# Splitting, turning and projecting ahead of the main loop in both feed-forward stages

## The chip, the cores and the metric

The kernel runs on all 8 cores of one Trainium2 chip, two cores to each of the 4 sequences of the batch. Each core works alone: there is no exchange between cores. The time is the device time of the slowest core, in microseconds.

The engines of a core are TensorE (PE in the profile, PEld its weight loads), VectorE (DVE), ScalarE (ACT), GpSimd (POOL) and SyncE (SP), which here only issues transfers. They run side by side and wait for each other by semaphores.

## The reference, cut to what matters

```python
def ffn(hidden_states, gate_w, gate_bias, We_gate, We_up, We_down, Ws_gate, Ws_up, Ws_down):
    # H = 128, E = 64 experts, F = 64, K = 8, G = 8 groups, TG = 4, SCALE = 2.5
    scores = jax.nn.sigmoid(x @ gate_w.T)
    sc = scores + gate_bias[None, :]
    group_scores = top_k(sc.reshape(T, G, E // G), 2)[0].sum(-1)
    # keep the TG best groups, mask the rest, take the K best experts of a token
    tw = take_along_axis(scores, tidx, axis=1)
    tw = tw / (tw.sum(-1, keepdims=True) + 1e-20) * SCALE
    w_dense = zeros((T, E)).at[arange(T)[:, None], tidx].add(tw)
    for e in range(E):                       # a scan in the reference
        y += w_dense[:, e, None] * ((silu(x @ We_gate[e]) * (x @ We_up[e])) @ We_down[e])
    return y + silu(x @ Ws_gate) * (x @ Ws_up) @ Ws_down

x = x + 0.5 * ffn(layernorm(x), ...)         # 4 x 1024 tokens of 128
x = x + attention(layernorm(x), ...)         # 16 heads of 64, rotary positions
x = x + 0.5 * ffn(layernorm(x), ...)
```

All is f32. Every expert is computed for every token, and the routing weight of a token that did not choose the expert is zero.

## The kernel before

**Stages.** `macaron` (L1335) runs three stages on each core: `ffn_stage` for all 1024 tokens of the core's sequence (stage 1, because the attention needs all of them), `attention_stage`, and `ffn_stage` for the core's own 512 tokens (stage 2). Between stages all engines meet.

**Precision.** A product of two f32 operands is made of three passes in a reduced format: high by high, low by high, high by low (`split_product`, L501). So each operand has a high half, which ACT writes as a copy into that format, and a low half, which the DVE or POOL gets by subtracting. The weights' low halves (`w_lo`) are made once, in stage 1 (`split` is true), and kept for stage 2.

**Steps.** Experts are taken in 32 pairs, with a shared expert ahead of them (pair -1). Tokens go in blocks of 512: `subs` is 2 in stage 1 and 1 in stage 2. Step k is pair k // subs - 1 and block k % subs, 66 steps in stage 1 and 33 in stage 2. A step has `gate(k)` and `up(k)` (3 matmuls of 512 columns each), for an expert `route(k)` (1 matmul, which spreads the routing weights of the pair over 128 partitions by means of `select` and `cw`), then ACT's silu, the DVE's products with the routing weight and with the up result (`hidden`), the split of h into `h_hi` (ACT, `high_half`) and `h_lo` (DVE or POOL, `low_half`), and `down` (3 matmuls, summed up over all steps). From pair `routed` on the weights come from a table in DRAM by DMA (`cw_wide`) and the step has no route.

**Kept steps.** The routing weights are there late: logits, sigmoid, a long chain of small DVE instructions that picks the groups and experts (L425 to L465, semaphore `picked`), then `tmp` (L473, semaphore `cw_ready`), its turning on TensorE (`transposes`, `cwt_done`), and the split of the turned weights into `cw` (ACT L351, DVE L478, `cwt_evac`) beside a plain copy `cw_t` (ACT L353, `cw_copied`) that goes to DRAM. Meanwhile the first `loose` steps (10 in stage 1, 9 in stage 2) are projected without a weight: ACT puts silu(gate) and up into the arena (`kept_sg`, `kept_up`, L338 and L340), and POOL multiplies them (`product`, L272). Then the main loop takes steps in the `order` 0 to subs + 1, followed by new and kept ones in turns: in stage 1 0, 1, 2, 3, 10, 4, 11, 5, 12, 6, ...; in stage 2 0, 1, 2, 9, 3, 10, 4, 11, 5, .... A down is issued `LAG` = 3 places behind its gate (L573 to L583).

**Buffers and waits.** gate and up have two PSUM banks each, so gate(k) waits until the evacuations of step k - 2 are made (L519 to L523). Routes have two banks as well: a route waits for `h_done` of the route two before it (L531). The routing weights are turned in the banks of the logits, which are those of the routes. `h`, `h_hi` and `h_lo` are rings of 4.

**Queues around the change.** Each engine takes its instructions strictly in the order in which the code issues them:

- SP: x (stage 1 only), constants, pairs 0 and 1, `twice`, the further pairs as slots come free (8 slots in stage 1, 12 in stage 2), then the store of `cw_t` and the loads of `cw_wide`.
- ACT: x_hi, the high half of pair 0 (`split_high`, L311), the sigmoids of the logits, then the kept steps with the other splits between them, `select` (L347), `cw`, `cw_t`, then the main loop.
- POOL: constants, the low halves of pairs 0 to `split_before` - 1 (`split_low`, L265; stage 1 only), a wait for `picked`, products of the first `subs` steps, more low halves, more products, then the main loop's low halves and products in turns.
- TensorE: transposes of x, logits, all kept gates and ups, the turning, and the main loop.

## Time and profile before

| | us |
|---|---|
| median of 3 runs | 519.75 (518.64 to 520.11) |
| the profiled execution | 518.55 |
| its span on the slowest core (core 0), first to last instruction | 516.7 |
| spans of the other cores | 513.5 to 515.5 |
| mean granted TensorE clock, core 0 | 0.959 |

| engine | busy us | share |
|---|---|---|
| TensorE, matmuls | 467.2 | 90% |
| DVE | 364.8 | 71% |
| ACT | 289.7 | 56% |
| POOL | 262.1 | 51% |

On core 0 stage 1 goes from 0 to about 175 us, the attention to 419, stage 2 to the end. Times below are counted from the span's start. A busy time says how long an engine had an instruction in work; the idle time in brackets behind a row of the timeline is what its engine stood before that instruction, with the instruction that released it. Matmuls are pipelined: the distance between two starts is the price of one, not its own duration.

### The profile page before, as it was taken

The numbers are of one execution on the slowest core, as the hardware profiler recorded it, in microseconds if no ns is written. First come the engines' busy times: TensorE is split into PE (matmuls) and PEld (weight loads), VectorE is DVE, ScalarE is ACT, GpSimd is POOL, SyncE is SP. The second block draws the span as 40 slices with busy tenths as digits, with TensorE's granted clock in tenths as the row PEclk, the third lists the DMA queues.
The fourth block names the chain that finished last, engine by engine and source line by source line (L and its number), as shares of the span: only waits on it lengthen the run. The fifth ranks groups of instructions, "written<-read, shape, count | busy, mean of one in ns | idle before, by whom it ended". The sixth has DMA issues, their size and how long they took to land. (4 is left out here: it accounts for less than half of the span.)

```text
span 516.7 us, 7108 instructions; the slowest of 8 cores (513.5 to 516.7 us)
## 1 busy us (share of the span) xinstructions
PE 467.2 (90%) x2200; PEld 303.4 (59%) x2200; DVE 364.8 (71%) x611; ACT 289.7 (56%) x473; POOL 262.1 (51%) x191
## 2 busy tenths in 40 slices
PE   0987999999999489899999999999999939799995
PEld 0865788888888265554444444444445428588883
DVE  4586887777777677888787878787751276377663
ACT  2594666666665445646565555555443227857772
POOL 1238856666664321165666656647371201366663
PEclk9997999999999989899999999999999966799999
DMA  6007356666447101111140313111110135098610
GB/s 190 19 28 175 100 141 187 164 183 169 125 127 217 27 1 41 37 36 43 30 73 21 73 31 63 42 46 39 21 22 1 21 73 179 13 237 232 156 41 22
DMA packets 30645, 44.51 MB, mean 86 GB/s; under 512 B 9168, under 2 KB 20560, under 8 KB 30480
## 3 DMA queue, kind: packets, MB, share of 16 engines
q1 hardware_dynamic: 30608, 44.06, 33.4%
q8 instruction: 18, 0.29, 0.2%
q14 instruction: 19, 0.16, 0.1%
HBM read 37.83 MB, written 0.68 MB: 75 GB/s over the span
## 5 line engine op out<-in xcount | busy, mean ns | idle before, releaser
L278 POOL TENSOR_TENSOR ffn_h_lo<-ffn_h,ffn_h_hi 128x512 fp32r<-128x512 f32 x62 | 80.1, 1292 | 65.0 <-ACT ffn_h_hi L334 65.0
L938 ACT ACTIVATE arena<-attn_st 128x1024 f32<-128x1024 f32 x64 | 65.5, 1023 | 59.0 <-PE attn_st L1262 57.5
L1061 DVE TENSOR_REDUCE attn_mx<-attn_max 128x2 f32<-128x1024 f32 x60 | 73.2, 1220 | 33.6 <-PE attn_max L1228 33.5
L502 PE MATMUL ffn_bank<-ffn_x_hi,ffn_w_hi 128*128 128x512 f32 x192 | 77.7, 405 | 0.0
L503 PE MATMUL ffn_bank<-ffn_x_hi,w_lo 128*128 128x512 f32 x192 | 77.5, 404 | 0.0
L504 PE MATMUL ffn_bank<-ffn_x_lo,ffn_w_hi 128*128 128x512 f32 x192 | 76.4, 398 | 0.0
L419 DVE TENSOR_TENSOR ffn_sgc<-ffn_bank,ffn_cw_wide 128x512 f32<-128x512 f32 x72 | 49.7, 691 | 32.6 <-ACT ffn_bank L361 31.9
L361 ACT ACTIVATE ffn_bank<-ffn_bank 128x512 f32<-128x512 f32 x72 | 41.9, 582 | 50.0 <-PE ffn_bank L504 49.8
L334 ACT ACTIVATE ffn_h_hi<-ffn_h 128x512 fp32r<-128x512 f32 x96 | 60.1, 626 | 17.1 <-DVE ffn_h L422 11.8
L1272 PE MATMUL attn_o_ps<-arena,attn_vp 128*64 128x512 f32 x256 | 69.0, 618 | 0.1
L856 POOL TENSOR_TENSOR arena<-arena 128x1024 f32<-128x1024 f32 x22 | 58.4, 2654 | 11.0 <-ACT arena L938 10.6
L422 DVE TENSOR_TENSOR ffn_h<-ffn_sgc,ffn_bank 128x512 f32<-128x512 f32 x80 | 55.0, 687 | 2.9 <-PE ffn_bank L504 0.2
L265 POOL TENSOR_TENSOR w_lo<-ffn_raw,ffn_w_hi 128x384 fp32r<-128x384 f32 x32 | 33.7, 1059 | 22.8 <-ACT ffn_w_hi L311 22.8
L504 PEld LDWEIGHTS ffn_bank<-ffn_x_lo,ffn_w_hi 128*128 128x128 f32 x192 | 37.5, 195 | 9.0
L845 POOL TENSOR_TENSOR arena<-arena 128x512 f32<-128x512 f32 x21 | 32.2, 1535 | 20.5 <-DMA arena<-arena 20.4
L502 PEld LDWEIGHTS ffn_bank<-ffn_x_hi,ffn_w_hi 128*128 128x128 f32 x192 | 37.3, 194 | 8.7
L503 PEld LDWEIGHTS ffn_bank<-ffn_x_hi,w_lo 128*128 128x128 f32 x192 | 37.1, 193 | 8.2
L502 PE MATMUL ffn_bank<-ffn_h_hi,ffn_w_hi 128*128 128x512 f32 x96 | 38.7, 403 | 3.1 <-POOL ffn_h_lo L278 3.1
L853 POOL TENSOR_TENSOR arena<-arena 128x1024 f32<-128x1024 f32 x8 | 19.1, 2381 | 41.8 <-PE attn_misc L1284 39.3
L503 PE MATMUL ffn_bank<-ffn_h_hi,w_lo 128*128 128x512 f32 x96 | 38.4, 400 | 0.0
L504 PE MATMUL ffn_bank<-ffn_h_lo,ffn_w_hi 128*128 128x512 f32 x96 | 37.8, 393 | 0.0
L1254 PEld LDWEIGHTS attn_st<-attn_q_hi,attn_k_hi 64*128 64x128 f32 x128 | 12.1, 185 | 42.6 <-issue 22.8
(225 smaller groups left out, 859.7 us busy)
## 6 DMA issues: line engine op xcount, KB each, us to landing
ffn_cw_wide<-routing SPq DMA_DIRECT2D x72, 256.0 KB, 4.2
ffn_raw<-in_w_pairs SPq DMA_DIRECT2D x64, 192.0 KB, 5.6
arena<-arena SPq DMA_DIRECT2D x84, 64.0 KB, 2.0
attn_rden<-softmax_sums SPq DMA_DIRECT2D x14, 128.0 KB, 3.2
arena<-in_rope SPq DMA_DIRECT2D x1, 1024.0 KB, 8.6
attn_w_raw<-in_w_kq SPq DMA_DIRECT2D x7, 128.0 KB, 2.7
x_sb<-in_x SPq DMA_DIRECT2D x2, 256.0 KB, 3.9
arena<-in_w_v SPq DMA_DIRECT2D x1, 512.0 KB, 8.9
```

Of the source, the lines that this page charges most:

```text
L278: nc.gpsimd.tensor_tensor(h_lo[:, i % H_RING, :], h[:, i % H_RING, :], h_hi[:, i % H_RING, :].bitcast(F32), ALU.subtract).then_inc(lo_done, 1)
L334: nc.scalar.activation(h_hi[:, i % H_RING, :], src, ACT.Copy).then_inc(hi_done, 1)
L361: nc.scalar.activation(dst, gate_ps[k % 2][:], ACT.Silu).then_inc(silu_done, 1)
L419: nc.vector.tensor_tensor(sgc[:, b, :], silu, factor, ALU.mult).then_inc(t_done, 1)
L422: nc.vector.tensor_tensor(h[:, i % H_RING, :], sgc[:, b, :], up_ps[b][:], ALU.mult).then_inc(h_done, 1)
L502: nc.tensor.matmul(out, hi, mov_hi, start=first, stop=False, **kw)
L503: nc.tensor.matmul(out, lo, mov_hi, start=False, stop=False, **kw)
L504: return nc.tensor.matmul(out, hi, mov_lo, start=False, stop=last, **kw)
L856: nc.gpsimd.tensor_tensor(acc_p[:], acc_p[:], slot(U, kb), ALU.add).then_inc(sum_pool, 1)
L938: nc.scalar.activation(p[:, g % RING, :, :], st[:], ACT.Exp, scale=HD ** -0.5).then_inc(exp_done, 1)
L1061: nc.vector.tensor_reduce(mx[:, qt, :, kh], max_out(U, n)[:], AX.X, ALU.max).then_inc(max_read, 1)
L1272: last = nc.tensor.matmul(o_ps[i * HD:(i + 1) * HD, :], vp[:, kb, at:at + HD], p[:, g % RING, i, :], start=(kb == 0), stop=(kb == KB - 1))
```

## The change

In both feed-forward stages:

- SP issues the transfer of `twice` ahead of all pairs instead of behind pair 1.
- ACT makes `select` right after x_hi, splits 2 (stage 1: 4) pairs ahead of the scores instead of 1, and the rest up to 5 pairs right behind the first scores. Before, 4 pairs in stage 1 and 2 in stage 2 were split up to the first kept step's end; the later splits stay where they are, less those that are made by then.
- POOL splits 5 low halves ahead of the products instead of 4 (stage 1), then waits for `cw_ready` (both blocks) instead of `picked`, then makes the products of subs + 3 kept steps in a row and only then the low halves of the pairs that follow.
- TensorE turns the routing weights ahead of kept step 9 (stage 2: 6) instead of behind the last kept step, and ACT copies the turned weights ahead of that step's evacuations. Ahead of step 11 (stage 2: 8) TensorE issues the first two routes.
- TensorE projects the two first new steps (gate and up of 10 and 11; stage 2: 9 and 10) behind the kept ones, ahead of the first down. In the main loop their gates and ups are gone, and the downs and routes of the first places stand alone.

No computation is added or left out.

```diff
@@ ffn_stage
+SPLIT_EARLY = (5, 5)
+SPLIT_FIRST = (2, 4)
+NEW_EARLY = 2
+SPREAD_FROM, ROUTE_FROM = (6, 9), (8, 11)
...
-        split_before = max(AHEAD, pair_of(loose - 1) + 1) if split else AHEAD
+        split_before = SPLIT_EARLY[subs - 1]
+        split_first = SPLIT_FIRST[subs - 1]
+        turn_at, route_at = SPREAD_FROM[subs - 1], ROUTE_FROM[subs - 1]
@@ sync
             sp.dma_start(sh_raw[:], dram["w_shared"]).then_inc(const_in, 16)
+            sp.dma_start(twice[:], dram["twice"]).then_inc(twice_in, 16)
...
-                if n == 1:
-                    sp.dma_start(twice[:], dram["twice"]).then_inc(twice_in, 16)
@@ gpsimd
             for n in range(split_before):
                 split_low(n)
-            pool.wait_ge(picked, 1)
-            for k in range(subs):
+            pool.wait_ge(cw_ready, subs)
+            for k in range(subs + LOOSE_FIRST + 1):
                 product(k)
             for k in range(loose):
                 for n in splits_at(k):
                     split_low(n)
-            for k in range(subs, subs + LOOSE_FIRST + 1):
-                product(k)
@@ scalar
-            split_high(0)
+            act.wait_ge(twice_in, 16)
+            nc.scalar.activation(select[:], twice[:, 0:2 * routed].unsqueeze(2).broadcast_to([P, 2 * routed, F]),
+                                 ACT.Copy).then_inc(selected, 1)
+            for n in range(split_first):
+                split_high(n)
             for g in range(subs):
                 act.wait_ge(logits_done, g + 1)
                 nc.scalar.activation(scores[:, BLOCK * g:BLOCK * (g + 1), :].rearrange("p n e -> p (n e)"),
                                      logit_ps[g][:, 0:BLOCK * E], ACT.Sigmoid).then_inc(scores_done, 1)
+                if g == 0:
+                    for n in range(split_first, split_before):
+                        split_high(n)
...
+            def copy_weights():
+
+                for g in range(subs):
+                    act.wait_ge(cwt_done, g + 1)
+                    nc.scalar.activation(cw[:, cols_of(g)], logit_ps[g][:], ACT.Copy).then_inc(cwt_hi, 1)
+                for g in range(subs):
+                    nc.scalar.activation(cw_t[:, cols_of(g)], logit_ps[g][0:E, :], ACT.Copy).then_inc(cw_copied, 1)
+
             for k in range(loose):
+                if k == turn_at:
+                    copy_weights()
...
-                if k == 0:
-                    for n in range(1, split_before):
-                        split_high(n)
@@ tensor
-            for k in range(loose):
+            for k in range(loose + NEW_EARLY):
+                if k == turn_at:
+                    pe.wait_ge(scores_done, subs)
+                    for g in range(subs):
+                        pe.wait_ge(cw_ready, g + 1)
+                        transposes(logit_ps, tmp, g, cwt_done)
+                if k == route_at:
+                    pe.wait_ge(cwt_evac, subs)
+                    pe.wait_ge(cw_copied, subs)
+                    pe.wait_ge(selected, 1)
+                    for n in range(subs, subs + LOOSE_FIRST):
+                        route(order[n])
                 gate(k)
                 up(k)
...
             for i in range(steps + LAG):
                 if i < steps:
                     k = order[i]
-                    if k >= loose:
+                    if k >= loose + NEW_EARLY:
                         gate(k)
-                    if k in choice_of:
+                    if k in choice_of and i >= subs + LOOSE_FIRST:
                         route(k)
-                    if k >= loose:
+                    if k >= loose + NEW_EARLY:
                         up(k)
```

The lines that the tensor and scalar engines lost behind the kept steps are those that stand above in the kept steps.

## Rows read from the trace of the kernel before

**Rows 1.** Table by stretches, TensorE: length, busy, clock, DMA share, GB/s.
```profile
35.95:40.95 5.00, 1.96 (x12) 1.00 0.14 33
...
42.30:48.90 6.60, 5.36 (x13) 0.51 0.79 198
...
60.00:170.00 110.00, 109.50 (x475) 1.00 0.58 154
```
**Rows 2.** Timeline, TensorE, first opening: start, duration, instruction, idle time before it.
```profile
24.79 0.46 PE L502 MATMUL ffn_bank<-ffn_x_hi,ffn_w_hi 128*128 128x512 f32 x1
...
34.56 0.40 PE L502 MATMUL ffn_bank<-ffn_x_hi,ffn_w_hi 128*128 128x512 f32 x1
...
37.26 0.65 PE L498 MATMUL ffn_bank<-ident,ffn_tmp 128*128 128x128 f32 x4 [0.71 <-DVE ffn_tmp L473]
39.60 0.70 PE L532 MATMUL ffn_bank<-ffn_cw,ffn_select 128*128 128x512 f32 x2 [1.69 <-DVE ffn_cw L478]
40.95 0.47 PE L502 MATMUL ffn_bank<-ffn_h_hi,ffn_sh_hi 128*128 128x512 f32 x1 [0.64 <-DVE ffn_h_lo L398]
...
44.19 0.80 PE L532 MATMUL ffn_bank<-ffn_cw,ffn_select 128*128 128x512 f32 x1 [1.24 <-DVE ffn_h L415]
...
52.20 0.40 PE L502 MATMUL ffn_bank<-ffn_x_hi,ffn_w_hi 128*128 128x512 f32 x1
```
**Rows 3.** Timeline, DVE, first opening.
```profile
23.45 0.23 DVE L434 TENSOR_TENSOR ffn_top<-ffn_top 128x64 f32<-128x64 f32 x1
...
25.65 0.94 DVE L438 TENSOR_TENSOR ffn_gs<-ffn_top,ffn_low 128x64 f32<-128x64 f32 x1
...
34.82 2.38 DVE L473 TENSOR_TENSOR ffn_tmp<-ffn_pick,ffn_wsum 128x512 f32<-128x512 f32 x2
...
40.05 2.16 DVE L398 TENSOR_TENSOR ffn_h_lo<-arena,ffn_h_hi 128x512 fp32r<-128x512 f32 x2 [0.76 <-ACT ffn_h_hi L334]
```
**Rows 4.** Timeline, TensorE, second opening.
```profile
439.90 0.40 PE L502 MATMUL ffn_bank<-ffn_x_hi,ffn_w_hi 128*128 128x512 f32 x1
...
448.13 1.21 PE L532 MATMUL ffn_bank<-ffn_cw,ffn_select 128*128 128x512 f32 x2 [3.16 <-DVE ffn_cw L478]
...
456.39 0.43 PE L532 MATMUL ffn_bank<-ffn_cw,ffn_select 128*128 128x512 f32 x1
...
457.44 0.43 PE L502 MATMUL ffn_bank<-ffn_x_hi,ffn_w_hi 128*128 128x512 f32 x1
```
**Rows 5.** Timelines, DVE and ACT, second opening.
```profile
438.01 0.69 DVE L473 TENSOR_TENSOR ffn_tmp<-ffn_pick,ffn_wsum 128x512 f32<-128x512 f32 x1
...
445.39 1.47 ACT L347 ACTIVATE ffn_select<-ffn_twice 128x1536 fp32r<-128x1536 f32 x1
```
**Rows 6.** Table by stretches, stage 2, all engines; the 0.81 and 1.00 are the clock.
```profile
451.60:457.60 6.00, 6.00 (x24) 4.97 (x24) 4.41 (x8) 3.38 (x7) 2.53 (x2) 0.81 0.82 193
457.60:508.70 51.10, 51.10 (x220) 40.82 (x218) 36.43 (x54) 35.16 (x67) 33.06 (x26) 1.00 0.57 147
```
**Rows 7.** Timeline, ACT, first opening.
```profile
17.19 0.38 ACT L322 ACTIVATE ffn_scores<-ffn_bank 128x256 f32<-128x256 f32 x1 [2.27 <-PE ffn_bank L559]
...
22.96 1.34 ACT L311 ACTIVATE ffn_w_hi<-ffn_raw 128x384 fp32r<-128x384 f32 x3
...
36.64 0.83 ACT L347 ACTIVATE ffn_select<-ffn_twice 128x768 fp32r<-128x768 f32 x1
37.37 1.17 ACT L351 ACTIVATE ffn_cw<-ffn_bank 128x512 fp32r<-128x512 f32 x2
38.44 1.06 ACT L353 ACTIVATE ffn_cw_t<-ffn_bank 64x512 f32<-64x512 f32 x2
```
**Rows 8.** Groups by line, POOL, 34 to 64: busy us, mean ns, idle before.
```profile
L278 POOL TENSOR_TENSOR ffn_h_lo<-ffn_h,ffn_h_hi 128x512 fp32r<-128x512 f32 x4 | 5.2, 1291 | 3.6 <-ACT ffn_h_hi L334 3.6
```
**Rows 9.** Timeline, POOL, first opening.
```profile
23.55 2.96 POOL L265 TENSOR_TENSOR w_lo<-ffn_raw,ffn_w_hi 128x384 fp32r<-128x384 f32 x3 [7.57 <-ACT ffn_w_hi L311]
34.86 3.47 POOL L272 TENSOR_TENSOR arena<-arena 128x512 f32<-128x512 f32 x2 [8.35 <-DVE ffn_wsum L465]
```

More of the change, by code:

```diff
@@ L560, in _ @@
                 last.then_inc(logits_done, 1)
-            for k in range(loose):
+            for k in range(loose + NEW_EARLY):
[10 more added lines that the diff above has]
+                        route(order[n])
                 gate(k)
                 up(k)
-            pe.wait_ge(scores_done, subs)
-            for g in range(subs):
-                pe.wait_ge(cw_ready, g + 1)
-                transposes(logit_ps, tmp, g, cwt_done)
-            pe.wait_ge(cwt_evac, subs)
-            pe.wait_ge(cw_copied, subs)
-            pe.wait_ge(selected, 1)
             for i in range(steps + LAG):
```

8 lines of the change are left out of this document (removed).

## The prediction

> **What bounds the kernel now.** I read the page's busy times first, where TensorE leads by far, and its slices, which are full but at the ends of the stages. The table by stretches then says what a microsecond is worth. In the steady part of the first feed-forward stage TensorE is busy 109.5 of 110 us at full clock, 475 matmuls [rows 1]: what leaves its queue or its waits ahead of that ends the kernel as much sooner. The opening of the stage is different. From 35.95 to 40.95 TensorE works 1.96 of 5 us, and from 42.3 to 48.9 it has a granted clock of 0.51, the 1.2 GHz level, 13 matmuls in 6.6 us [rows 1]. The timeline names what it stood for: 0.71 us for the weights of the choice (L473), 1.69 for their turned low half (L478), 0.64 for h_lo, 1.24 at a route for h: 4.28 us [rows 2], and L473 itself was slow, 2.38 us for two [rows 3]. The second opening has one wait of 3.16 us, again for L478, ahead of the routes at 448.13 [rows 4]; the DVE had its weights ready at 438.70 (438.01 and 0.69), over 5 us before the transposes that stand behind the last kept step, and ACT made select behind them, 1.47 us [rows 5]. After it come a half-rate piece and 6 us at a granted clock of 0.81 [rows 6].
>
> So the time lies in two handovers, from kept steps (k < loose) to the main loop. Call G1 the start of the first gate that both versions issue in the main loop: gate(12) at 52.20 in stage 1 [rows 2], gate(11) at 457.44 in stage 2 [rows 4]. Behind G1 the order is the same in both. The gain is how much earlier the two come.
>
> **The unit prices.** At full clock 42 matmuls start between 24.79 and 34.56 [rows 2]: 9.77/42 = 0.233 us each, so a gate with its up is 1.40, a down 0.70, a route 0.23. Four transposes are 0.65 [rows 2]. A 128x512 product on the DVE is 0.69 [rows 5], of which back to back some 0.62 until the next start; an ACT copy 0.59 (1.17 for two [rows 7]); h_lo on POOL 1.29 [rows 8].
>
> **Opening 1, part by part.** *Splits ahead, select ahead.* ACT gets select (0.73 us from its start at 36.64 to the next at 37.37) and three more splits (1.34 for three) into the 2.27 us that it idles ahead of the first scores at 17.19, and one split more behind them [rows 7]. 0.73 + 1.34 = 2.07: it fits, nothing moves, and select leaves the path. The DMA of twice goes ahead of pair 0 in SP's queue: each pair is issued one issue (some 0.5 us) later, against a first split now some 0.7 us later itself; cost 0. POOL then does its five low halves from about 15.7 to 20.6 (2.96 for three [rows 9]) and none at 23.55. This matters to the DVE: L435, L436 and L438, each like the L434 of 0.23 us, took 0.94 while POOL worked (the last of the three stands for them) [rows 3, 9]. Saved: 3 x 0.71 = 2.1; given back: up to 0.35, where the last low half overlaps L426. *POOL waits for cw_ready, not picked.* L473 took 2.38 for two, with POOL's product started beside it at 34.86 [rows 3, 9]; alone two are 1.30 (0.69 for one in stage 2 [rows 5], 0.61 for a second). Saved 1.1. So cw_ready(2) moves from 37.20 to 37.20 - 1.75 - 1.1 = 34.35. The new wait holds back on POOL the five products and what is behind them, the splits of pairs 5 and 6; the product of step 0 starts at 34.4, 0.5 earlier than now, and is wanted at 38.7.
>
> The Trainium skill, GPSIMD Engine Reference, section Specifications, says that GpSimd shares its SBUF interfaces with VectorE and that DVE instructions with two SBUF inputs contend. By that rule moving the low halves forward frees the DVE chain, as the 0.23 against 0.94 here says too; it also speaks against this change, since the five products in a row then stand beside the h_lo of steps 0 and 1. The priced rows hold that: those two took 2.16 [rows 3], and I keep 1.08 each.
>
> *Turning inside the kept steps.* TensorE reaches the transposes (now ahead of step 9) at 34.56 [rows 2], 0.2 us after cw_ready: no wait. 8 transposes 1.15, to 35.7; steps 9 and 10 to 38.5. ACT ends step 8 at 35.66 (select at 36.64 less about 0.98 for step 9's two), then copies: 1.17 + 1.06 [rows 7], in starts 2.0, to 37.7, which puts the silu of step 9 from 35.66 to 37.7 and its up copy to 38.7. On ACT's queue behind the copies only kept step 9 waits, and behind that TensorE's gate(11), due at 39.0: cover 0.3 us. cwt_evac is done at about 37.6, the routes at 38.5 don't wait. *Two new steps early* (10 and 11): gates and ups end at 40.4. So 4.28 us of idle are gone by here.
>
> *What is late next.* Now the DVE is. h_hi(0) at 38.7 to 39.3, h_lo(0) and (1) to 41.5 (2 x 1.08), then h(2) to 42.1, h(3) to 42.8, h_lo(2) to 43.6, step 10 (L419, L422) to 44.95, h_lo(3) to 45.6, h(4) to 46.2. TensorE has only downs (0.70) and routes (0.23) to do beside it, because it has done the gates already: down(0) 40.45 to 41.2, then waits for h(2) to 42.25 (1.05 us), down(1), route, down(2) with 0.25 waited, route of step 11 at 45.0 (0.65 waited), down(3) at 45.65 (0.4), down(4) at 46.95 behind POOL's 1.29 (0.35). G1 comes at 47.65. That is 52.20 - 47.65 = 4.55 earlier, with 2.7 us of new waits in smaller pieces. Each restart costs 0.07 (0.47 for the first matmul instead of 0.40), 5 of them 0.35 [rows 2]. The clock in this stretch the trace of before can't show: between 0 (stays at 2.4 GHz, as over 24.8 to 42) and 13 matmuls at 0.43 instead of 0.233 = 2.6 us. I take 0.45, near the lower end, since waits of up to 1.5 us in it swallow slow matmuls. **Opening 1: 4.55 - 0.35 - 0.45 = 3.75.**
>
> **Opening 2.** One block of tokens, w_lo is kept from stage 1, POOL has no splits, and the DVE chain ends at 438.70 as now [rows 5]. ACT makes select (1.47 [rows 5]) and two splits, 2.3 together, ahead of the scores, with some 0.8 us of cover, which a late twice would eat up. Three splits behind the scores push the silu of step 0 by 1.3 us, and gate(2) wants its up copy; cover 1 us, gone only if pair 4 lands a microsecond late. Transposes go in at step 6, at 439.90 [rows 4], to 440.5; then steps 6 and 7, two routes, steps 8, 9 and 10: 5 x 1.40 + 0.47 more, 447.95. ACT, copying at 440.8 to 441.8, keeps pace. Main loop: h_hi(0) 446.1, h_lo(0) 447.4, h(1) 448.0, h(2) 448.6, h_lo(1) 449.35, step 9 to 450.7, h_lo(2) 451.3, h(3) 451.9, POOL's low half of step 9 to 452.65. TensorE waits 0.3 + 0.6 + 0.3 + 0.4 and comes to G1 at 453.4, 4.04 earlier. Off: 4 restarts 0.3; and the 0.81 level, now over the 24 matmuls from 451.6 to 457.6 [rows 6], meets more matmuls: 0 to 1.0, I take 0.4. **Opening 2: 4.04 - 0.3 - 0.4 = 3.3.**
>
> Behind G1 nothing changes; the SP queue stores cw_t about 2 us earlier in stage 1 and 6 in stage 2, and TensorE comes 3.75 and 3.3 earlier: the loads keep their lead, cost 0. Sum 3.75 + 3.3 = 7.05. The profiled execution took 518.55 (span 516.7 and 1.85 around it): 511.5. The median, 519.75, is 1.2 above it: **512.7**.
>
> **Rivals.** *The clock falls again in both handovers* (0.2). For: in the new schedule TensorE still waits 2.7 of 6 us, much like the 4.3 before the fall at 42.3. Against: the pieces are short, and work stands between them. It costs the 2.6 us less the 0.45 taken, in opening 1, and some 1.5 in opening 2 (8 matmuls slow by 0.2 each): 512.7 + 3.6 = 516.3. *The DVE chain isn't relieved* (0.12): then cw_ready stays at 36.2 and TensorE stands 1.6 us before the transposes, with the same DVE work behind: 514.3. *The DVE keeps ahead* (0.06): h_lo at 0.69 and waits half as long, 2 us less: 510.7. *Nothing is gained*, the handover only moves its waits (0.02): 519.75. *The 0.81 level holds* (0.05), the case on the slower side. Its place is the dense stretch behind G1: denser matmuls on all cores set it off sooner and it doesn't go away. At it a matmul takes 0.262 (456.39 to 457.44 [rows 4], 4 starts), 0.029 more. In stage 2 alone, some 236 matmuls: 6.8 us, 519.5, no change; in stage 1 too, 540 more: 15.7 us, 535. It is slower from 7.05/0.029 = 243 matmuls on. Against it: 60 to 170 and 457.6 to 508.7 ran at 1.00 [rows 1, 6]. The Trainium skill, TensorE: Matmul & The Clock Gate, Part 1, tells of a limiter that takes a die to 13/16 when three cores run dense matmuls and keeps it there while the load lasts. By that rule this rival would be the rule; here the level shows and goes away under the same load, so it has a small chance.
>
> **How the numbers follow.** Forecast 0.55, rivals 0.2, 0.12, 0.06, 0.02, and 0.05 (0.02 of it near 519.5, 0.03 slower). The range, 509.5 to 516.5, takes in the first four. 0.3% is 1.6 us, about what a measurement of this kernel tells from no change: faster 0.93, same 0.04, slower 0.03.
>
> **What would show it.** L435, L436, L438 near 0.25 and L473 near 1.3; transposes and routes of both stages without an idle time ahead of them; POOL products from 34.4; then idle pieces of 0.3 to 1.1 us before downs and routes with h and h_lo of the DVE as releasers; gate(12) near 48.4 and gate(11) near 454 less the 3.75. It is wrong if a wait over 1.5 us stands ahead of the transposes, if gate(2) waits for ACT in stage 2, or if the granted clock behind G1 isn't 1.00.

## The result, and the profile after

The changed kernel took **513.07 us** (median of 4 runs, 512.20 to 514.17) against 519.93 for the kernel before on the same chip: a ratio of 0.9887, 95% interval 0.9857 to 0.9917. The forecast was 512.7, range 509.5 to 516.5. The profiled execution took 513.26 us, with a span of 511.5 on its slowest core, core 7; the one of before took 518.55.

```profile
core: us from the first to the last instruction, mean granted TensorE clock
...
core 7: 511.5 us, clock 0.962
```

TensorE is busy 466.8 us of 511.5. In its 40 slices, before and then after, the dips of the two openings are smaller (fourth slice 7 to 8, 35th 7 to 9). The four low ones that are left are the start, the two changes of stage and the end.

```profile
## 1 busy us (share of the span) xinstructions
PE 466.8 (91%) x2200; PEld 299.6 (59%) x2200; DVE 363.7 (71%) x611; ACT 290.5 (57%) x473; POOL 259.8 (51%) x191
```
```profile
PE   0987999999999489899999999999999939799995
```
```profile
PE   1998999999999389899999999999999948999995
```

**The first opening.** The timeline of TensorE, kernel after, core 7 (start, duration, instruction, idle time before it), answers to [rows 2]:

```profile
32.71 1.03 PE L507 MATMUL ffn_bank<-ident,ffn_tmp 128*128 128x128 f32 x8
...
36.37 0.63 PE L541 MATMUL ffn_bank<-ffn_cw,ffn_select 128*128 128x512 f32 x2
...
38.60 0.47 PE L511 MATMUL ffn_bank<-ffn_h_hi,ffn_sh_hi 128*128 128x512 f32 x1
...
40.92 0.50 PE L541 MATMUL ffn_bank<-ffn_cw,ffn_select 128*128 128x512 f32 x1 [1.40 <-DVE ffn_h L424]
...
42.68 0.54 PE L511 MATMUL ffn_bank<-ffn_h_hi,ffn_w_hi 128*128 128x512 f32 x1 [0.33 <-DVE ffn_h_lo L407]
43.02 0.63 PE L512 MATMUL ffn_bank<-ffn_h_hi,w_lo 128*128 128x512 f32 x1
...
47.18 0.39 PE L511 MATMUL ffn_bank<-ffn_x_hi,ffn_w_hi 128*128 128x512 f32 x1
```

The turning at 32.71 and the routes at 36.37 have no idle time in front. What is left stands behind the first down, and VectorE's h and h_lo release it. Of the other seven cores six have no idle time ahead of the turning either, and core 1 has 0.27 us. The 0.63 us at 43.02 is a matmul at the lower clock level: the table by stretches (length, busy, count, clock, DMA share, GB/s) shows half rate only between 42.3 and 46.5 in this opening behind the turning.

```profile
42.30:46.50 4.20, 3.85 (x10) 0.59 0.97 233
46.50:49.00 2.50, 2.50 (x12) 1.00 1.12 233
```

VectorE and GpSimd in the same stretch, timelines of core 7, to be read beside [rows 3, 9]:

```profile
22.52 0.23 DVE L444 TENSOR_TENSOR ffn_low<-ffn_low,ffn_top 128x64 f32<-128x64 f32 x1
...
31.50 1.29 DVE L482 TENSOR_TENSOR ffn_tmp<-ffn_pick,ffn_wsum 128x512 f32<-128x512 f32 x2
...
37.35 2.80 DVE L407 TENSOR_TENSOR ffn_h_lo<-arena,ffn_h_hi 128x512 fp32r<-128x512 f32 x2 [1.61 <-ACT ffn_h_hi L344]
```
```profile
14.36 4.83 POOL L270 TENSOR_TENSOR w_lo<-ffn_raw,ffn_w_hi 128x384 fp32r<-128x384 f32 x5 [0.91 <-ACT ffn_w_hi L314]
32.87 6.73 POOL L277 TENSOR_TENSOR arena<-arena 128x512 f32<-128x512 f32 x5 [13.68 <-ACT arena L358]
```

L444 is back at 0.23 and L482 takes 1.29, where its counterpart L473 took 2.38; the five products now lie beside h_lo(0) and (1), which take 2.80 instead of 2.16.

**Part by part.** A stretch means the same events on every core: opening 1 from the first gate of the shared expert to gate(12), opening 2 from the same gate of stage 2 to gate(11), "between" from the end of stage 1 (the first transpose of y_t) to the first logits of stage 2, that is the attention with its neighbours. Means over 8 cores of one profiled execution each, worked out from the starts in the timelines:

| stretch | before | after | difference |
|---|---|---|---|
| opening 1 | 31.89 (31.2 to 32.7) | 28.99 (28.6 to 29.5) | -2.90 |
| from gate(12) to the end of stage 1 | 121.23 | 121.68 | +0.45 |
| between | 252.53 (252.2 to 252.9) | 254.21 (252.2 to 256.1) | +1.68 |
| opening 2 | 28.24 (27.5 to 28.7) | 24.59 (24.0 to 25.1) | -3.65 |

The time ahead of the first gate of stage 1, where nothing but the order of loads and splits changed, scatters between 17.6 and 19.7 us over the cores of the two; its mean was 18.9 before and 18.3 after.

On core 0, whose trace the prediction used, opening 1 fell from 32.68 to 29.00, 3.68 us, and opening 2 from 28.63 to 24.69, 3.94 us: forecast were 3.75 and 3.3. What wasn't forecast is the 1.68 us in between, where no line was changed. Two rows of core 7 show it. The first is the attention's first turn of the negated maxima, after which the clock falls; the stretches behind it have 0.72 and 0.50. The second is the first logit of stage 2, which waits 2.47 us for its constants; on core 1 the same wait is 1.51.

```profile
208.69 0.66 PE L1251 MATMUL attn_misc<-ident,attn_neg 128*128 128x128 f32 x4 [1.95 <-DVE attn_neg L1083]
...
425.46 0.42 PE L566 MATMUL ffn_bank<-ffn_gw_hi,ffn_x_hi 128*128 128x64 f32 x1 [2.47 <-POOL ffn_gw_lo L262]
```
```profile
208.69:212.19 3.50, 3.43 (x17) 0.72 0.31 76
212.19:215.69 3.50, 3.50 (x13) 0.50 0.08 21
```
```profile
421.01 0.39 PE L566 MATMUL ffn_bank<-ffn_gw_hi,ffn_x_hi 128*128 128x64 f32 x1 [1.51 <-DVE ffn_x_lo L396]
```

**How the experiments are compared.** In many executions some cores, mostly in pairs, ran 8 to 54 us longer at a granted clock of 0.93 or less, whatever the kernel, and as the cores work alone I compare the mean span of the cores with a granted clock of at least 0.955. These are the counted cores below. Two cores of "splits late" lie just under that limit (514.2 and 514.9 us at 0.953 and 0.949); with them its difference would be -4.0. The kernel before has 514.35 (90 core spans), 514.26 (52) and 513.85 (84) on the three chips used. Differences below are to the kernel before on the same chip, with 95% intervals worked out from the scatter of the core spans, each taken as independent. The three stretches are means over the counted cores of a single profiled execution, 4 to 8 cores, so 0.3 us between two kernels there says little.

| kernel | opening 1 | opening 2 | between | mean core span against before |
|---|---|---|---|---|
| before | 31.9 | 28.2 | 252.5 | 0 |
| changed, once more | 29.0 | 24.7 | 252.8 | -5.27 ± 0.8 |
| stage 1 alone | 29.3 | 27.8 | 252.5 | -3.04 ± 0.6 |
| stage 2 alone | 31.4 | 24.4 | 253.6 | -3.24 ± 0.8 |
| no early new steps | 30.0 | 25.3 | 253.7 | -3.91 ± 0.6 |
| turned late | 28.9 | 24.6 | 253.7 | -4.55 ± 0.6 |
| splits late (stage 1) | 30.7 | 24.3 | 253.7 | -4.21 ± 0.7 |
| GpSimd waits for `picked` | 29.4 | 24.4 | 253.7 | -5.26 ± 0.6 |
| GpSimd steered by VectorE | 26.8 | 25.0 | 252.9 | -6.99 ± 0.6 |
| routing constants kept | 28.8 | 24.3 | 253.5 | -5.02 ± 0.6 |
| filled wait in the attention | 28.7 | 24.4 | 253.1 | -5.45 ± 0.5 |
| steered, kept, split held back | 27.0 | 24.5 | 252.5 | -8.10 ± 0.5 |

### The profile page after: what moved, and what is told of

Same layout as the page of the kernel before. It is cut to its first block and busy times, and to the rows that moved or that the text cites. A ratio compares the mean times of both kernels' runs of the same rounds, so it can differ in the third digit from the quotient of the medians.

```text
span 511.5 us, 7108 instructions; the slowest of 8 cores (507.6 to 511.5 us)
## 1 busy us (share of the span) xinstructions
PE 466.8 (91%) x2200; PEld 299.6 (59%) x2200; DVE 363.7 (71%) x611; ACT 290.5 (57%) x473; POOL 259.8 (51%) x191
## 5 line engine op out<-in xcount | busy, mean ns | idle before, releaser
L511 PE MATMUL ffn_bank<-ffn_x_hi,ffn_w_hi 128*128 128x512 f32 x192 | 76.6, 399 | 0.0
L512 PE MATMUL ffn_bank<-ffn_x_hi,w_lo 128*128 128x512 f32 x192 | 76.3, 397 | 0.0
L513 PE MATMUL ffn_bank<-ffn_x_lo,ffn_w_hi 128*128 128x512 f32 x192 | 75.3, 392 | 0.0
L858 POOL TENSOR_TENSOR arena<-arena 128x512 f32<-128x512 f32 x21 | 30.7, 1464 | 20.0 <-DMA arena<-arena 19.9
L277 POOL TENSOR_TENSOR arena<-arena 128x512 f32<-128x512 f32 x19 | 25.7, 1369 | 24.8 <-ACT arena L358 13.7
```

Of the source, the lines that this page charges most:

```text
L511: nc.tensor.matmul(out, hi, mov_hi, start=first, stop=False, **kw)
L512: nc.tensor.matmul(out, lo, mov_hi, start=False, stop=False, **kw)
L513: return nc.tensor.matmul(out, hi, mov_lo, start=False, stop=last, **kw)
```

## The experiments

**One stage at a time.** The edit makes the change depend on the stage: `NEW_ORDER` is (False, True) for stage 1 alone (its first entry is stage 2) and (True, False) for stage 2 alone, and each changed place asks for it, as here:

```diff
+        new = NEW_ORDER[subs - 1]
+        new_early = NEW_EARLY if new else 0
...
-            for k in range(loose + NEW_EARLY):
-                if k == turn_at:
+            for k in range(loose + new_early):
+                if new and k == turn_at:
```

> The change in the first stage alone; the second stage opens as in the kernel before. Theory (each opening has its own gain, and the two add): from the first shared gate to gate(12) 29.0 us where the kernel before takes 31.9 (mean of the cores), the second stage's opening stays at 28.2; with nothing else moved the time is 519.9 - 2.9 = 517.0, range 515.5 to 518.0. In the kernel after, the stretch between the stages (attention) was 1.7 us longer on average than before. If that is due to the new first opening (the work behind it runs at other moments), it shows here too and the time is 518.7. If it is chance of the execution, the stretch is 252.5 as often as 254.2, and it comes in other cores. Rival (the openings do not add, as the slower core of a handover sets the end): 518.5 to 519.9.

> The change in the second stage alone; the first stage opens as in the kernel before. Theory: the second stage's opening takes 24.6 us where the kernel before takes 28.2, everything ahead of it is as before: 519.9 - 3.65 = 516.25, range 515.3 to 517.3. Its matmuls at the level between full and half rate (granted clock 0.81), 8 to 29 on every core before, are gone, since the pauses at the end of the opening are gone. Rival (that level follows from the work of the whole kernel and not from the pauses): it stays, and the gain is 3.65 less some 1 us, so 517.2. If the longer attention of the kernel after comes from the new first opening, it is 252.5 here.

Measured: -3.04 and -3.24, together -6.28 ± 1.0, against -5.27 ± 0.8 for both. The openings are those of the full change to 0.3 in the changed stage, and those of before to 0.5 in the other. So each opening has its own gain, and the rival (no adding up) falls for the openings; for the whole, the sum and the pair differ by 1.0 ± 1.3, which leaves it open. The stretch in between is 252.5 with stage 1 alone and 253.6 with stage 2 alone; in the second, two of six counted cores carry the excess. So the new first opening isn't needed for it.

The 0.81 level, which 8 to 29 matmuls of opening 2 had on every core of the kernel before (they start 0.262 apart), doesn't follow the edit. In that one profile it also stood in opening 1, on cores 4 to 7 for 6.1 to 7.5 us. With stage 1 alone the second opening is that of before, and the level is all but gone from it on all 8 cores (half rate stands there, 7 to 13 matmuls); with stage 2 alone the first opening is that of before, and it has no such level either. So it came with the execution or the chip, and what sets it off stays open. The two unchanged openings are also shorter here, 31.4 and 27.8 against 31.9 and 28.2. Against these the change is worth about 2.1 to 2.4 us in opening 1 and 3.1 to 3.4 in opening 2, less than the 2.90 and 3.65 above.

**The same kernel once more.**

> The changed kernel once more, for the spread. If the longer attention (mean of the cores 254.2 against 252.5) is chance, its cores here differ from those of the first profile: core 7 had 2.4 us from a spell at half rate at the attention's first turns and about 1 us from late constants of the second stage. A repetition without these is at 511; with them at 513. If it is systematic, the mean of the cores is again 254 and the time 513.1.

The four counted cores of the profiled execution have 253.0, 252.8, 252.5 and 252.6 in between: the extra 1.68 us isn't a fixed cost of the change. Over the first nine kernels with the new second opening, the first logit waited over 1.95 us on 21 of 72 cores (1.3 us above the usual 1.50 on average, so 0.4 us per core), over the two with the old one (before, stage 1 alone) on 1 of 16. It is never both cores of a pair. These counts are from all cores' timelines. With so few cores of the old opening, and cores of a pair not independent, this hints at an effect of the new one and doesn't show it; a cause isn't shown either.

**Without the early new steps.**

```diff
-NEW_EARLY = 2
-SPREAD_FROM, ROUTE_FROM = (6, 9), (8, 11)
+NEW_EARLY = 0
+SPREAD_FROM, ROUTE_FROM = (6, 9), (8, 10)
...
-            for k in range(loose + NEW_EARLY):
+            for k in range(loose + 1):
...
-                gate(k)
-                up(k)
+                if k < loose:
+                    gate(k)
+                    up(k)
```

> The changed kernel without its early new steps: gate and up of the first two steps with new weights are projected only in the main loop, as before; splits, routing transposes and products stay as changed. Theory: in the first opening VectorE is the bound at the end (it reaches the first kept step's half late), so the pause of TensorE that two gate and up pairs (4 x 3 matmuls of 512 columns, some 2.6 us of work) now fill comes back, and with it a spell of half rate: 1.5 to 3 us slower than the changed kernel in the first stage. In the second stage two pairs likewise fill some 2.6 us of the wait for the routing weights, of which the kernel after has 1.06 us of pauses left: 1 to 2.5 us slower there. Sum 515.5 to 518 against 513.1. Rival (the early steps only move work, and the splits and the transposes bring the gain): within 0.5 us of the changed kernel.

The wait comes back ahead of the first down, 2.50 us on core 4, and 2.36 us at a route in stage 2 (its timeline):

```profile
37.67 0.77 PE L511 MATMUL ffn_bank<-ffn_h_hi,ffn_sh_hi 128*128 128x512 f32 x1 [2.50 <-DVE ffn_h_lo L407]
...
441.79 0.50 PE L541 MATMUL ffn_bank<-ffn_cw,ffn_select 128*128 128x512 f32 x1 [2.36 <-DVE ffn_h L424]
```

But the openings lengthen by 1.0 and 0.6 us alone: 1.36 ± 0.8 for the whole, a little over half of the least expected (2.4). A wait that returns as one piece replaces several small ones, and the gates that weren't done early are work to do beside VectorE later. I had priced the piece and not what it replaces. The spell of half rate expected in the first opening is there on seven of eight cores.

**Turned late.** The turning goes back behind all kept steps; the early steps stay, behind it.

```diff
-        turn_at, route_at = SPREAD_FROM[subs - 1], ROUTE_FROM[subs - 1]
+        turn_at, route_at = loose, loose + 1
...
+            copy_weights()
             for i, k in enumerate(order):
                 if k >= loose:
```

> The changed kernel with the routing weights turned behind all kept steps, as before, instead of ahead of the last one (first stage) or the last three (second stage); the early new steps lie behind the turning, splits and products as changed. Figures are means over the cores. Theory (what the change gains in the second opening comes from turning early: the chain turning, ScalarE's copies, VectorE's subtraction, shared expert's half is then covered by three kept steps): second opening 26 to 27 us against 24.6, since the two early steps cover only some 2.8 us of what was a 4 us chain; first opening, which moves by one kept step, 29.1 to 30. The whole 1.5 to 3 us slower than the changed kernel, 510.6 to 512. Rival (the early new steps alone cover the chain, wherever the turning stands): both openings within 0.4 us of the changed kernel, 509.2. Together with the kernel without early steps (second opening 25.3) it says how the second opening's 3.65 us are shared out.

The theory falls, and the rival holds: both openings are those of the changed kernel, 28.9 and 24.6. The chain of turning, copies and subtraction costs one wait of 0.48 us (core 1):

```profile
441.09 0.73 PE L542 MATMUL ffn_bank<-ffn_cw,ffn_select 128*128 128x512 f32 x2 [0.48 <-DVE ffn_cw L488]
...
445.50 0.50 PE L542 MATMUL ffn_bank<-ffn_cw,ffn_select 128*128 128x512 f32 x1 [0.29 <-DVE ffn_h L432]
```

So for opening 2: neither edit 27.8 (stage 1 alone, which also lacks the select and splits ahead), turning early alone 25.3, early steps alone 24.6, both 24.6. The two cover the same wait; either brings most of it, and they don't add. Select, `twice` and the splits ahead are in all of these but the first, and what they are worth in opening 2 wasn't taken apart.

**Splits late.** In stage 1, ScalarE's splits of four weights go back behind the first kept step.

```diff
-SPLIT_FIRST = (2, 4)
+SPLIT_FIRST = (2, 1)
...
-                if g == 0:
+                if g == 0 and subs == 1:
                     for n in range(split_first, split_before):
                         split_high(n)
...
+                if k == 0 and subs == 2:
+                    for n in range(split_first, split_before):
+                        split_high(n)
```

> The changed kernel with the first stage's weight splits of ScalarE back behind the first kept step, where they were; the second stage and all other parts as changed. Figures are means over the cores. Theory (the early splits free ScalarE and GpSimd at the handover: GpSimd takes the low parts behind the splits, so with late splits its five 4.8 us subtractions again lie beside VectorE's selection): VectorE's routing chain is some 2 to 3 us later, opening 1 30.5 to 32 us against 29.1, the whole 1.4 to 2.9 us slower than the changed kernel. Rival (the order of waits on VectorE and the early steps bring the gain, the splits are beside the point): opening 29.1 to 29.6, the whole within 0.5 us.

GpSimd's low halves are late with them and lie beside the selection again, and a 64-column instruction of VectorE takes 0.95 instead of 0.23. GpSimd, then VectorE, core 1:

```profile
23.64 3.94 POOL L270 TENSOR_TENSOR w_lo<-ffn_raw,ffn_w_hi 128x384 fp32r<-128x384 f32 x4 [6.83 <-ACT ffn_w_hi L314]
```
```profile
23.54 0.23 DVE L446 TENSOR_TENSOR ffn_top<-ffn_top 128x64 f32<-128x64 f32 x1
23.80 0.95 DVE L447 TENSOR_TENSOR ffn_low<-ffn_low,ffn_top 128x64 f32<-128x64 f32 x1
```

Opening 1 is 30.7, 1.7 us longer than the 29.0 of the changed kernel, in the range expected (30.5 to 32); the whole 1.1 ± 1.1 slower, under the 1.4 to 2.9 expected. Of what opening 1 gains this is the largest part found.

**GpSimd waits for `picked` again.**

```diff
-            pool.wait_ge(cw_ready, subs)
+            pool.wait_ge(picked, 1)
```

> The changed kernel with one wait of GpSimd put back: its products of the kept steps wait for the picked experts again, as before, and no longer for the finished routing weights, so they run beside VectorE's last routing instructions. All else is the changed kernel. Figures are means over the cores. Theory (part of the first opening's gain is that VectorE's chain is no longer slowed by GpSimd's products): VectorE's two routing-weight products take 2.4 us each again instead of 1.3, the routing weights come 1 to 2 us later, and VectorE, which sets the end of the opening, ends later by that less what the products gain by starting earlier: opening 1 in 29.5 to 30.8 us against 29.1, the whole 0.4 to 1.7 us slower. Rival (what GpSimd takes from VectorE it gives back by being ahead later, so the sum is the same): opening 29.1, within 0.3 us. Rival 2 (the products ahead are worth more than the slower chain): 28 to 28.8, faster by 0.3 to 1 us.

```profile
31.82 2.40 DVE L482 TENSOR_TENSOR ffn_tmp<-ffn_pick,ffn_wsum 128x512 f32<-128x512 f32 x2
34.92 1.38 DVE L487 TENSOR_TENSOR ffn_cw<-ffn_bank,ffn_cw 64x512 fp32r<-64x512 f32 x2 [0.70 <-ACT ffn_cw L350]
38.03 3.04 DVE L407 TENSOR_TENSOR ffn_h_lo<-arena,ffn_h_hi 128x512 fp32r<-128x512 f32 x2 [1.74 <-ACT ffn_h_hi L344]
```

The collision is there as expected, 2.40 us instead of 1.29 (VectorE, core 1). But VectorE's next wait shrinks from 1.65 (core 7 of the changed kernel) to 0.70, opening 1 is 29.4 against 29.0, and the whole is the same within 1.0 us, -5.26. The first rival fits best: of the 1.1 us that the prediction put down as saved by this wait, 0.4 at the most can be seen in the opening and nothing in the whole.

**GpSimd steered by VectorE.** In stage 1 five low halves are done early, two more and products 0 and 1 during the search for the 4 groups and 8 experts, and the other products from cw_ready on.

```diff
-SPLIT_EARLY = (5, 5)
+SPLIT_EARLY = (5, 7)
...
+            pool.wait_ge(dve_seq, 19)
+            for n in range(first_lows, split_before):
+                split_low(n)
+            pool.wait_ge(dve_seq, 25)
+            for k in range(2):
+                product(k)
             pool.wait_ge(cw_ready, subs)
-            for k in range(subs + LOOSE_FIRST + 1):
+            for k in range(2, subs + LOOSE_FIRST + 1):
                 product(k)
```

> A step beyond the change, first stage only: GpSimd's heavy work is steered by VectorE's progress. Two more weights are split early; their low parts are taken during VectorE's selection search, which reads little, products 0 and 1 run then, and the others wait for the routing weights as now. Theory (VectorE's two low halves of 2.80 us each, which were forecast at 2.16 and are slowed by GpSimd beside them, set the end of the opening): the low halves come down to 1.3 to 2.2 us each, the opening gets 1.0 to 1.4 us shorter, 27.8 to 28.1 against 29.1, and the whole the same. Rival (the low halves are slowed by something else, or the selection search is now slowed by as much): opening 28.8 to 29.8, no gain.

The 2.80 us in the theory above stands for the two low halves together, not for each. Opening 1 takes 26.8 us, 2.2 less than the changed kernel, where 1.0 to 1.4 were expected, and the whole gains another 1.7 (-6.99 against -5.27). GpSimd, then VectorE, core 4:

```profile
24.19 2.00 POOL L270 TENSOR_TENSOR w_lo<-ffn_raw,ffn_w_hi 128x384 fp32r<-128x384 f32 x2 [4.15 <-DVE ffn_gs L454]
27.46 2.55 POOL L277 TENSOR_TENSOR arena<-arena 128x512 f32<-128x512 f32 x2 [1.27 <-DVE ffn_sc L470]
33.72 3.80 POOL L277 TENSOR_TENSOR arena<-arena 128x512 f32<-128x512 f32 x3 [3.71 <-DVE ffn_tmp L489]
```
```profile
28.64 0.21 DVE L475 MATCH_REPLACE8 ffn_pick<-ffn_best,ffn_sc 128x64 f32<-128x64 f32 x1
...
38.28 1.30 DVE L414 TENSOR_TENSOR ffn_h_lo<-arena,ffn_h_hi 128x512 fp32r<-128x512 f32 x2 [1.61 <-ACT ffn_h_hi L351]
39.61 1.28 DVE L431 TENSOR_TENSOR ffn_h<-arena,ffn_bank 128x512 f32<-128x512 f32 x2
```

The two h_lo fall from 2.80 to 1.30. The products at 27.46 take 1.28 each beside the search, and the search keeps its 0.21 per MATCH_REPLACE8: here the two don't hinder each other. TensorE's longest wait behind the first down is then 0.60, and its waits there add up to 0.9 us on every core instead of 1.7 to 2.8. So what bounded the changed kernel's first opening was GpSimd in VectorE's way. The edit moves two low halves and two products at once; what each is worth wasn't taken apart.

The edit isn't confined to stage 1, as its expectation has it: its waits and the two early products stand in stage 2 too. There the opening became 0.3 to 0.4 us longer, and the rows say why. The two products outlast the search, the next instruction of VectorE takes 1.39 us instead of 0.42, and TensorE waits ahead of the turning. VectorE, then TensorE, core 0:

```profile
429.71 1.39 DVE L477 SCALAR_TENSOR_TENSOR ffn_pick<-ffn_pick,ffn_scores 128x256 f32<-128x256 f32 x1
```
```profile
433.05 0.63 PE L514 MATMUL ffn_bank<-ident,ffn_tmp 128*128 128x128 f32 x4 [0.78 <-DVE ffn_tmp L489]
```

So the last kernel steers stage 1 alone.

**Routing constants kept.** `gw_hi`, `gw_lo`, the bias and `twice` stay from stage 1; stage 2 loads only the shared expert's weights.

```diff
+            if split:
+                sp.dma_start(gate_w[:], dram["gate_w"]).then_inc(const_in, 16)
+                sp.dma_start(gate_bias[:], dram["gate_bias"].partition_broadcast(P)).then_inc(const_in, 16)
             sp.dma_start(sh_raw[:], dram["w_shared"]).then_inc(const_in, 16)
...
+            if split:
+                pe.wait_ge(gw_split, 2)
```

> The changed kernel, with the split routing weights, their bias and the doubling constant kept in memory from the first stage instead of loaded and split again in the second. Theory (the attention part of the kernel came out longer after the change on some cores as the second stage's first logits waited for constants that landed 6 to 7 us after their issue instead of 3.5 to 5): that wait of TensorE, 1.50 us on most cores and 2.5 to 3.6 us on about one in four, is gone or down to what the normalised tokens need; the mean over the cores falls by at least 0.4 us (late cores) and up to 1.9 us (the 1.50 us as well), the slowest core more than the mean. Rival (the 1.50 us is the wait for the tokens themselves and only the late landings go): 0.4 us on the mean, 0.5 to 1 us on the slowest core. Rival 2 (late landings come back as waits for the shared expert's weights, loaded in the same batch): nothing.

The late cores are gone: the first logit waits 1.41 us on all eight cores. But the whole gains nothing (-5.02), and the stretch in between is 253.2 to 253.7 on each of the six counted cores. The reason is a new collision. GpSimd's split of the shared weights now starts over 2 us earlier in VectorE's work, beside the normalising of the tokens, whose four instructions together take 1.87 us instead of 1.11, and the turning of the tokens waits 5.66 us instead of 4.66. VectorE, GpSimd and TensorE of core 4, then VectorE of the changed kernel (repeated run, core 6), which has GpSimd's first row at 420.33:

```profile
418.47 0.40 DVE L80 TENSOR_TENSOR ffn_stat<-ffn_stat 128x4 f32<-128x4 f32 x1
418.90 1.87 DVE L82 TENSOR_SCALAR arena<-x_sb,ffn_scores,ffn_stat 128x128 f32<-128x128 f32 x4
```
```profile
418.35 0.50 POOL L265 CAST ffn_sh_hi<-ffn_sh_raw 128x384 fp32r<-128x384 f32 x1 [18.50 <-DMA ffn_sh_raw<-in_w_shared]
418.93 0.99 POOL L267 TENSOR_TENSOR ffn_sh_lo<-ffn_sh_raw,ffn_sh_hi 128x384 fp32r<-128x384 f32 x1
```
```profile
420.92 1.08 PE L511 MATMUL ffn_bank<-ident,arena 128*128 128x128 f32 x4 [5.66 <-DVE arena L82]
```
```profile
418.51 1.11 DVE L82 TENSOR_SCALAR arena<-x_sb,ffn_scores,ffn_stat 128x128 f32<-128x128 f32 x4
```

**Filled wait in the attention.**

```diff
             def turn_max(U):
-                pe.wait_ge(neg_done, U + 1)
                 if U == 0:
                     pe.wait_ge(v_act, V_GROUPS)
+                    for _ in range(8):
+                        nc.tensor.matmul(misc[:], x_hi[:, 0:P], x_hi[:, 0:BANK], start=True, stop=True)
+                pe.wait_ge(neg_done, U + 1)
```

> The changed kernel with 8 filler matmuls of 512 columns (some 1.8 us of work that goes nowhere) in the 1.95 us wait ahead of the attention's first turn of the negated maxima, the wait after which most cores fall to half rate. The filler's columns are not part of what is computed. Theory (TensorE falls to half rate there because it waited): the granted clock in the 12 us behind that turn is 1.0 on all cores of an undisturbed die instead of a loss of 0, 1.7 or 3.4 us; the attention part comes down from 252.5 to 256 us to 251 to 252 us, the mean over the cores by about 1.5 us, and the spread of the cores as well. Rival (the fall has its cause in the whole mix of short matmuls around it, not in that one pause): the loss stays in multiples of 1.68 us, nothing gained, or lost by as much as the filler lies in the way (0.3 us).

The wait is gone and so is the fall behind it. TensorE's timeline and stretches, core 0:

```profile
207.07 2.12 PE L1249 MATMUL attn_misc<-attn_x_hi 128*128 128x512 f32 x8 [0.69 <-ACT attn_vp L944]
209.03 0.60 PE L1253 MATMUL attn_misc<-ident,attn_neg 128*128 128x128 f32 x4
```
```profile
209.03:212.53 3.50, 3.12 (x20) 1.00 0.21 57
212.53:216.03 3.50, 3.50 (x24) 1.00 0.18 42
```

The 12 us behind that turn are at full clock on all 8 cores. Over the other twelve profiles, 65 of the 82 counted cores lost 1.7 or 3.4 us there (length times one minus clock). The other 17 lost nothing, though they had the same wait. One of them is core 1 of the changed kernel's repeated run:

```profile
208.67 0.66 PE L1251 MATMUL attn_misc<-ident,attn_neg 128*128 128x128 f32 x4 [1.95 <-DVE attn_neg L1083]
```
```profile
208.67:220.67 12.00, 11.61 (x70) 1.00 0.18 45
```

On each of these 17 the half-rate spell at the change from stage 1 to the attention was longer than usual. Counted from the first transpose of y_t to 12 us behind the turn, the clock cost 5.1 us on 66 of the 82 cores, in whichever of the two places, and 6.8 or 8.5 on the other 16; of these 16, five are in the first profile of the changed kernel and none in that of the kernel before. With the filler it cost 5.1 on six cores and 3.4 on two. So filling the wait takes away the fall right behind it, but the wait alone doesn't bring the fall, and against a usual core the filler saves nothing on six cores and 1.7 us on two. And no wait is left ahead of the turn on any core, so the filler ends after the maxima are ready and delays the turn, by up to 1 us. The mean span gains only 0.2 ± 1 us over the repeated run: a gain isn't shown, and a shorter filler wasn't tried.

**All together.** The steering in stage 1 alone, the kept constants, and one line that holds GpSimd's split of the shared weights in stage 2 back until the tokens are normalised:

```diff
+            if not split:
+                pool.wait_ge(xn_ready, 1)
             nc.gpsimd.tensor_copy(sh_hi[:], sh_raw[:]).then_inc(shared_split, 1)
```

> The changed kernel with GpSimd steered by VectorE's progress in the first stage alone (the second stage's opening was 0.4 us longer with it) and the routing constants kept from the first stage, but GpSimd's split of the shared expert's weights in the second stage held back until VectorE has normalised the tokens: without that hold VectorE's 4 normalisations took 1.87 us each instead of 1.11 where the split ran beside them. Figures are means over the cores. Theory: first opening 26.8, second 24.5, attention part 252.3 without the late cores: 509.2 - 2.3 - 0.4 = 506.5, and the slowest core comes down by more than the mean, to a time near 510. Rival (the held split makes the first shared gate late): a new wait of 0.3 to 1 us ahead of it in the second stage and 507.3.

It took 509.50 us (median of 6 runs, 507.95 to 511.35) against 517.79 for the kernel before on its chip: a ratio of 0.9845, interval 0.9814 to 0.9875. The mean core span is 8.10 ± 0.5 shorter, 2.8 ± 0.9 more than the changed kernel gained. Core 4, VectorE and TensorE: the normalising is back at 1.11 (for the four, as the 1.87 in the expectation also is) and the two waits at 4.66 and 1.41, without a new one ahead of the shared gate.

```profile
415.99 1.11 DVE L82 TENSOR_SCALAR arena<-x_sb,ffn_scores,ffn_stat 128x128 f32<-128x128 f32 x4
```
```profile
417.25 1.09 PE L520 MATMUL ffn_bank<-ident,arena 128*128 128x128 f32 x4 [4.66 <-DVE arena L82]
419.75 0.42 PE L580 MATMUL ffn_bank<-gw_hi,ffn_x_hi 128*128 128x64 f32 x1 [1.41 <-DVE ffn_x_lo L408]
```

## Why the prediction came true, and where it didn't

The total held: 513.07 against 512.7. Its parts held less well.

- **Where the time lies.** Right. Two openings hold the gain, and with one stage changed at a time the changed stage's opening moves by over 2 us and the other by 0.5 or less.
- **Opening 1, forecast 3.75.** 3.68 on core 0, 2.90 over the cores; cores 4 to 7 started from some 31.2 and not 32.7. Against the unchanged opening on the chip of the experiments it is 2.4 or less, so this is the term of the sum that was too large by most. The step "VectorE is what is late next" was right in kind, releasers h and h_lo, waits of 1.7 to 2.8 us where 2.7 was forecast.
- **The price of h_lo(0) and (1).** The term "those two took 2.16, and I keep 1.08 each" was too small: 2.80. The prediction named the Trainium skill, GPSIMD Engine Reference, section Specifications, by which GpSimd and VectorE contend for shared SBUF interfaces, and then held the old row to be enough; this case's trace agrees with the page, 1.40 each beside five products and 0.65 each without them. With GpSimd out of the way the opening was 2.2 us shorter.
- **"POOL waits for cw_ready: saved 1.1."** The row was right (1.29), the worth wrong: with the old wait VectorE loses 1.1 us there, its wait for ScalarE's copies takes up most of it, and the whole is unchanged within 1.0 us.
- **Turning inside the kept steps.** No idle time ahead of turning or routes, as forecast, but for 0.27 us on core 1. Yet its share of the openings' gain was none that can be seen once two new steps are early. The prediction's schedule counts the wait once, so its sum isn't off by this; what it doesn't see is that either edit covers most of the second opening's wait.
- **Opening 2, forecast 3.3.** 3.94 on core 0, 3.65 over the cores, 3.1 to 3.4 against the unchanged opening on the chip of the experiments. The waits were forecast at 1.6 and are 1.0; and the 0.81 level, charged at 0.4, is gone from all eight cores, but not by the change, as it is also missing from the unchanged openings of the experiments. The rival in which it holds behind G1 fell: the stretches there ran at 1.00. The rule beside it (the Trainium skill, TensorE: Matmul & The Clock Gate, Part 1, by which the level takes a whole die and stays while the load lasts) isn't borne out here: in the first profiles the level left, or was absent, under the same load, and where it did hold, for some 160 us of the attention in the changed kernel's repeated profile, it held on cores 2 to 5 and not on a die.
- **"Behind G1 nothing changes, cost 0."** This step failed in the profiled execution. In stage 1 cores 0, 6 and 7 lost 1.0 us behind gate(12), waiting for h_lo. On core 0 two of VectorE's h_lo take 1.58 and 1.18 us there instead of 0.69, with a low half and a product of GpSimd beside them. The second ends at 52.94, just ahead of the down that waited, though the profile names no releaser (VectorE, then TensorE):

```profile
51.76 1.18 DVE L407 TENSOR_TENSOR ffn_h_lo<-ffn_h,ffn_h_hi 128x512 fp32r<-128x512 f32 x1
```
```profile
53.04 0.47 PE L511 MATMUL ffn_bank<-ffn_h_hi,ffn_w_hi 128*128 128x512 f32 x1 [0.37 <-issue]
```

  These cores had a half-rate spell ahead of it, but so had core 4, which lost nothing. With steering none of 16 cores lost it (121.4), but none of the 8 of the filled-wait kernel did either, whose first stage is the changed one; that steering removes the loss isn't shown. Between the stages 1.68 us were lost in the profiled execution, and 1.0 us on the mean of the nine kernels with the new second opening that load the constants again, by the clock at the start of the attention and by late constants, on some cores each. Whether the change brings these losses stays open: the repeated run had 0.2 us more than the kernel before. The span of the profiled execution shrank by 5.2 us (516.7 to 511.5), not by 7.05.
- **Why the median agreed all the same.** The median fell by 519.93 - 513.07 = 6.86 us, while the cores fell by 5.1 to 5.3 on average. A median of slowest cores takes the worst of eight each time, from only 4 executions of each kernel; on another chip the kernel before had a median of 517.79. That the forecast of 7.05 met 6.86 is in part luck: opening 1 and the stretches behind it came out worse than forecast for the mean core, and the slowest cores fell by more than the mean.

## What to carry to other kernels

When a change moves work of GpSimd, ask what VectorE does at that moment: put GpSimd's work beside VectorE's search instructions (MAX8, MATCH_REPLACE8) or its idle time, not beside its products that read both operands from SBUF or beside its normalisations, and steer it by VectorE's own progress. See to it that it also ends with the search: in stage 2 it didn't, and the opening grew. Two ways to cover the same wait needn't add, so price each with the other in place. A gain that is worked out at a handover has to be followed to the end of the kernel, through waits that no line of the change touches.

## What the runs showed of the hardware

- Beside GpSimd a VectorE instruction of 0.23 us took 0.95, one of 0.42 took 1.39, one of 0.16 took 0.40, and a row of four normalisations 1.87 instead of 1.11. The MATCH_REPLACE8 stayed at 0.21, and GpSimd was itself not slowed beside it (1.28 us a product). VectorE's products of a kept half with a PSUM bank (L424) took 1.28 us for two beside GpSimd's low halves, and 1.28 where GpSimd stood still.
- A wait of 1.95 us in the attention was followed within 12 us by a spell at the 1.2 GHz level, which cost 1.7 or 3.4 us of matmul time, on 65 of 82 cores; with the wait filled, these 12 us were at the 2.4 GHz level on 8 of 8.
- The shared expert's weights landed 3.1 to 7.2 us after their issue in stage 2 where the routing constants were loaded too, and 2.3 to 2.6 where those were kept. Where the constants were loaded, in every pair of cores at least one had the usual wait of 1.50 us, however late the other was.
